# All eight experts written out in TensorE's program, in place of a two-round loop over four of them

**Trace summary.** The page is one execution under the profiler, slowest core; times in us unless marked ns, Lnnn a source line. Parts: engine busy times, 40 slices in busy tenths (PEclk is TensorE's granted clock), DMA queues, the critical chain, the costliest instruction groups (busy, mean ns, idle before and its releaser), DMA issues.

```text
span 492.7 us, 15132 instructions
## 1 busy us (share of the span) xinstructions
PE 427.8 (87%) x5194; PEld 384.0 (78%) x5195; DVE 279.9 (57%) x582; ACT 216.3 (44%) x363; POOL 235.1 (48%) x275
## 2 busy tenths in 40 slices
PE   0678879898988989999999999964999997999980
PEld 0456657677744889999999999964999997999970
DVE  2788889897359265656565656543255555333320
ACT  5613556455650045454545454533255555233320
POOL 5758777767764676652343324333143244213121
PEclk9999989899998699999999999988899999999995
DMA  8995441100022536456523452342415412111120
GB/s 284 329 404 162 150 161 43 43 21 23 21 68 104 204 99 212 110 175 155 149 50 109 138 149 53 109 141 32 143 23 149 141 21 24 13 21 12 20 23 11
DMA packets 18239, 53.00 MB, mean 108 GB/s; under 512 B 2888, under 2 KB 11464, under 8 KB 16110
## 3 DMA queue, kind: packets, MB, share of 16 engines
q1 hardware_dynamic: 9532, 36.92, 21.5%
q0 software_dynamic: 8240, 14.03, 14.5%
q10 hardware_dynamic: 432, 1.57, 0.9%
HBM read 45.83 MB, written 8.91 MB: 111 GB/s over the span
## 4 chain that ended last, share of the span: by engine, by line
PE 57%; issue 4%; DVE 2%; ACT 1%; DMA 1%; ACTq 1%; POOL 0%; DVEq 0%; POOLq 0%
PE bank L1453 37%; PE bank L1463 16%; PE bank L1440 2%; DVE area_h L1201 1%; PE bank L1431 1%; PE bank L1243 1%; DMA out<-area_n,idx_end 1%; DVE area_h L1206 1%; PE bank L1426 1%; ACT w_hi L696 0%; POOL out L627 0%; ACT area_h L794 0%; ACTq L696 0%; ACT area_n L809 0%; ACTq L311 0%
## 5 line engine op out<-in xcount | busy, mean ns | idle before, releaser
L1453 PE MATMUL bank<-area_h,w_hi 128*128 128x128 f16 x2240 | 197.3, 223 | 15.7 <-issue 14.4
L1453 PEld LDWEIGHTS bank<-area_h,w_hi 128*128 128x128 f16 x2240 | 155.3, 100 | 18.7 <-issue 15.5
L1453 PE MATMUL bank<-area_h,w_lo 128*128 128x128 f16 x1120 | 156.8, 222 | 0.0
L1463 PE MATMUL bank<-w_hi,area_h 128*128 128x256 f16 x560 | 103.3, 273 | 0.5 <-DVE area_h L1206 0.5
L800 ACT ACTIVATE area_h<-area_h 128x512 f16<-128x512 f32 x70 | 44.1, 630 | 121.7 <-DVE area_h L1201 104.6
L1453 PEld LDWEIGHTS bank<-area_h,w_lo 128*128 128x128 f16 x1120 | 88.1, 100 | 0.0
L1018 DVE SCALAR_TENSOR_TENSOR w_lo<-staged,w_hi (+1 forms) x64 | 60.9, 988 | 44.0 <-ACT w_hi L696 44.0
L1463 PE MATMUL bank<-w_lo,area_h 128*128 128x256 f16 x280 | 76.4, 273 | 0.0
L614 POOL DMA_INDIRECT out<-area_n,idx_now x33 | 56.5, 1711 | 27.1 <-POOL area_n L608 27.1
L606 POOL COPY idx_now<-scatter_i 128x1 int32 (+1 forms) x33 | 10.2, 309 | 116.1 <-DMA out<-area_n,idx_now 116.1
L1201 DVE SCALAR_TENSOR_TENSOR area_h<-bank,area_h 128x512 f32<-128x512 f32 x70 | 48.0, 686 | 26.7 <-PE bank L1453 26.7
(11 more groups left out here) (197 smaller groups left out, 550.9 us busy)
## 6 DMA issues: line engine op xcount, KB each, us to landing
staged<-in_moe_w SPq DMA_DIRECT2D x16, 1536.0 KB, 7.3
c_rows<-w_lo SPq DMA_DIRECT2D x8, 256.0 KB, 2.2
area_h<-in_x SPq DMA_DIRECT2D x1, 1536.0 KB, 18.9
area_x<-in_x_cols SPq DMA_DIRECT2D x5, 256.0 KB, 2.6
w_lo<-in_int_w ACTq DMA_DIRECT2D x1, 768.0 KB, 7.0
w_hi<-in_mlp_w SPq DMA_DIRECT2D x1, 768.0 KB
area_x<-in_x_cols SPq DMA_DIRECT2D x1, 768.0 KB, 21.2
area_x<-c_rows,gather_i POOLq DMA_INDIRECT x40, 3.5
```

Source lines behind the costliest of these rows:

```text
L1453: last = mm(ps[:, f * P:(f + 1) * P], part[:, col:col + P], rows[:, xp * KC + k, :], start=(i == 0), stop=(i == 3 * KC - 1))
L1463: last = mm(y, hid[:, f, :], w[:, at:at + D], start=(f + i == 0), stop=(f == FC - 1 and i == 2))
```

**Timings so far.**

- time, median of 3 runs: 494.09 us (492.73 to 494.88)
- profiled execution: 494.44 us, span 492.7 us
- TensorE matmul busy in the span: 427.8 us (87%)
- weight load of TensorE, VectorE, ScalarE, GpSimd busy: 384.0, 279.9, 216.3, 235.1 us
- chain that ended last: TensorE 57% of the span, issue 4%
- gate and up matmuls (L1453): 2240 + 1120, mean 223 and 222 ns; idle before 15.7 us, of it 14.4 us "issue"
- DMA queue of kind instruction, q8: 25 packets, 0.41 MB

**Reference program.**

```python
x = x + _L0_ffn_ref(_L0_cond_ref(x, ...), router_w, router_b, gate_w, up_w, down_w)

def _L0_ffn_ref(x, router_w, router_b, gate_w, up_w, down_w):   # E=8, H=256, F=1024
    logits = jnp.einsum('bth,eh->bte', x, router_w) + router_b
    topv, topi = jax.lax.top_k(logits, 2)
    gates = jax.nn.softmax(topv, axis=-1)
    def body(acc, inputs):
        e, gw, uw, dw = inputs
        w = jnp.sum(gates * (topi == e), axis=-1)
        h = jax.nn.silu(jnp.einsum('bth,fh->btf', x, gw)) * jnp.einsum('bth,fh->btf', x, uw)
        y = jnp.einsum('btf,hf->bth', h, dw)
        return (acc + y * w[..., None], None)
```

**Modification.** The run-time loop of two rounds is gone: TensorE's program now has the code of all eight experts one after the other, each with its own first slot and its own run-time loop over further slots. The table is read at constant places in place of places worked out from the round. The other engines' programs are the same.

```diff
-            def next_expert(first_slot, e, buf):
-                pe.wait_ge(lo_split, e * NPC + NPC)
-                slot(first_slot, buf, (buf - 1) % NBUF)
-
-            def load_last(four, buf, least, most):
-
-                return pe.value_load(ctl[0:1, ds(four * NBUF + (ENDS + 1 + buf), 1)], min_val=least, max_val=most)
+            def load_last(e):
+
+                return pe.value_load(ctl[0:1, ENDS + 1 + e:ENDS + 2 + e], min_val=e, max_val=NSLOT - E + e)
+
+            def expert(e, before, last):
+
+                if e > 0:
+                    pe.wait_ge(lo_split, e * NPC + NPC)
+                    slot(before + 1, e % NBUF, (e - 1) % NBUF)
+                with pe.If(before + 1 < last):
+                    with pe.Fori(before + 2, last + 1) as s:
+                        slot(s, e % NBUF, e % NBUF)
...
-            with pe.Fori(0, E // NBUF) as four:
-                before = load_last(four, -1, -1, NSLOT - 2)
-                last = load_last(four, 0, 0, NSLOT - 2)
-                for buf in range(NBUF):
-                    with pe.If(before + 1 < last):
-                        with pe.Fori(before + 2, last + 1) as s:
-                            slot(s, buf, buf)
-                    if buf + 1 < NBUF:
-                        following = load_last(four, buf + 1, 0, NSLOT - 2 if buf + 2 < NBUF else NSLOT - 1)
-                        next_expert(last + 1, four * NBUF + (buf + 1), buf + 1)
-                    else:
-                        with pe.If(four < E // NBUF - 1):
-                            next_expert(load_last(four, buf, 0, NSLOT - 2) + 1, four * NBUF + NBUF, 0)
-                    before, last = last, following
-            last = pe.value_load(ctl[0:1, ENDS + E:ENDS + E + 1], min_val=E - 1, max_val=NSLOT - 1)
+            before = pe.value_load(ctl[0:1, ENDS:ENDS + 1], min_val=-1, max_val=-1)
+            for e in range(E):
+                last = load_last(e)
+                expert(e, before, last)
+                before = last
             for h in range(2):
                 slot_down(last, h, (E - 1) % NBUF, ps_y_last)
```

**Forecast.** The prediction took TensorE to bound the expert stage: 6.99 us of idle time plus 1.75 us of clock, together 8.7 us, off 494.09 gave 485.4 us; it predicted 485.2 us, range 478 to 489.

**After the run.** The kernel now needs 2.4% less time.

The changed kernel takes 482.77 us (median of 4 runs, 480.58 to 483.85) against 494.26 us (492.73 to 494.88): a ratio of 0.9758, 95% interval 0.9728 to 0.9787, so 11.5 us or 2.4% faster. The profiled execution took 483.75 us, with a span of 482.0 us (492.7 before).

What follows compares the result with a forecast made beforehand.

Steps and rivals of the forecast that it cites:

- TensorE sets the end in this stage: Expert stage: TensorE's matmuls busy 118.00 of 118.00 us (205 to 323 us), so its idle time comes off almost in full.
- The stop of 6.99 us and 1.75 us of clock go away: One slot after the first stop: read as the loop's jump back; removing it saves 6.99 + 1.75 us, together 8.7 us.
- The other two stops are skips over the loop of an expert with a single slot: TensorE's stops of 4.27 and 3.16 us at slot starts: read as jumps over single-slot experts' loops, remaining in the new code.
- The first stop may belong to the loop's If and go with it: Alternative for the 4.27 us stop: it goes too, with a like loss of clock, giving about 479.5 us.
- The other two stops get no term in the sum, as if they stayed as they are: Stops of 4.27 and 3.16 us: their skips remain in the new code, so the sum counts no change for them.
- The way to the other side: Stops are weight waits, or 6.99 us returns at the longer code's forward skips: about 494 us; chance 0.08 for the same.

**Why the prediction came out as it did.**

The prediction was 485.2 us (its sum gave 485.4) with a range of 478 to 489 and 0.88 for faster; the kernel takes 482.77 us, 11.5 us less than before.

**The main cause** is the jump back that the loop made between its rounds. In the kernel before, TensorE stood still for 6.99 us one slot behind expert 4's first, and its next 48 matmuls took 4.43 us in place of 2.68 us; in the changed kernel that slot follows without a gap and its 48 matmuls take 2.68 us. That is 8.74 us of the 10.7 us by which the profiled spans differ. The cause is the jump and not the rest of the loop: with the loop's computed table reads and its If put back around all eight experts, but with one round, no stop came back at this place (484.99 us). With a jump back and a skip put into the changed kernel at a place that had been free of stops, TensorE stood still there for 4.39 us and the kernel took 490.27 us.

The Trainium skill (Runtime: NRT & Kernel Launch, Instruction fetch mechanics) states that code is brought in ahead in order, in blocks of 256 instructions, and that a jump to code outside the blocks at hand waits for a fetch. The traces agree. The DMA queue q8, of kind "instruction", carries only packets of 16,384 bytes: 25 in the kernel before and 21 in the changed one; 24 and 21 when the code of both is moved 36 matmuls on; 23 with the jump and skip put into the changed kernel. They are taken here to be TensorE's code, since only its program differs between these kernels, and since none comes for 69 us (228.9 to 297.9 us of the changed kernel) while TensorE goes round the loop of one slot. Two of them landed within the stop of 6.99 us, the second at 342.78 us, and TensorE went on at 345.42 us. (Times of single packets are from the packed traces.)

**TensorE sets the end in this stage**: held. It is busy for 118.00 of 118.00 us between 205 and 323 us before and after, and the balance of its stops (-10.59 us) accounts for the difference of the spans (10.7 us).

**The stop of 6.99 us and 1.75 us of clock go away**: held; no stop is left there and its 48 matmuls take 2.68 us, together 8.74 us. Of the 1.75 us some 0.17 us is the restart and not the clock: behind a stop of 1.40 us in the changed kernel, at a granted clock of 1.00, the same 48 took 2.85 us.

**The other two stops are skips over the loop of an expert with a single slot**: held. Experts 3 and 6 have one slot each, and the stops lie just behind them. The profile of the changed kernel names VectorE's split of the low weights (DVE w_lo L1018) as what ended one of them, but 44 pieces of weights were ready where 40 were needed. Code that never runs, put behind an If at two places that had been free of stops, made new stops there of 5.66 and 3.41 us. When the expert stage's code was moved 36 matmuls on, with nothing else changed, both stops vanished and the kernel took 476.35 us in its one run. These stops too are waits for code: of the 16 at a skip or within the slot behind it, in all eight traces, 14 ended 2.28 to 2.96 us after a packet of q8 had landed, and two 1.46 and 1.50 us after, whether they lasted 0.28 or 5.70 us.

**The first stop may belong to the loop's If and go with it** (the prediction's case of about 479.5 us): it did not. That stop was 5.61 us without the If and 5.70 us with the If put back.

**The other two stops get no term in the sum, as if they stayed as they are**: this step failed. The first grew from 4.27 to 5.61 us and lost 0.70 us more of clock, together +2.04 us; the second fell from 3.16 to 1.40 us and lost nothing of clock any more, together -3.39 us. Their sum, -1.35 us, with -0.50 us at the first slot, is what the forecast of 8.7 us lacked in the profiled spans; the remaining 0.8 us up to the medians' 11.5 us is less than the spread of the runs (3.3 us). The length of a skip's stop depends on where its code lies in the program, and the change moved the two skips, from 30 and 15 instructions behind a multiple of 256 to 18 and 57. What differs is when the packet is started: in the five stops of 5.12 to 5.70 us it was 1.86 to 2.42 us after TensorE had stopped, in the six of 0.28 to 1.40 us 1.86 to 3.17 us before. That the two changes largely cancelled is luck: with the same kernel's code moved 36 matmuls on, its 476.35 us lie below the range.

**The way to the other side**, stops that are no jumps or that come back elsewhere: it did not happen, neither in the change nor in the placement that was meant to swap the stops. With the code of the changed kernel moved 108 matmuls on, it stopped for 4.71 and 2.69 us at the same two experts' starts and took 484.78 us. But placement weighs as much as the change: the kernel before, with its loop and its code moved 36 matmuls on, took 481.34 us, as little as the changed kernel. Its two skip stops were gone but for 0.28 us and 0.49 us within the next slot, and the jump back still stopped it for 3.89 us and slowed the next 48 matmuls by 1.80 us. So the jump back costs 5.7 to 8.7 us, by where the code lies; with the same shift in both kernels the change is worth 481.34 - 476.35 = 5.0 us, the latter from a single run on another chip.

What stays open is the rule that leads from a jump's place to the start of its packet, and so to its stop.

**What to carry to other kernels.**

When an engine stands still at "issue" behind a run-time loop or If, count the jumps that are taken there and look whether the stops follow them. A stop that vanishes when unrelated code ahead is made longer, as the two of 5.61 and 1.40 us did here, is likely one of the program and not of the data. A name that the profile gives for such a stop can be that of the last event before it: check by counting whether what was waited for had long been there. Writing out a loop saves the far jump, but judge such a change by more than one placement of the code, for here 36 extra matmuls ahead of the loop (a ratio of 0.9756) were worth as much as the change itself (0.9758). The packets of the instruction queue, counted on the page, tell whether code was brought in more often: 25 before the change, 21 after it.

**What the runs showed of the hardware.**

- A far jump of TensorE stopped it for 3.89 to 6.99 us, and a skip for anything between nothing and 5.70 us. The stop at a skip over eight copies of a slot's code (3.41 us) was no longer than the one at a skip over two (5.66 us). The jump back inside a loop over one copy of a slot, about 262 instructions, cost nothing: 118.00 of 118.00 us busy across such loops.
- Code came in packets of 16,384 bytes, which took 0.9 to 1.8 us each, and TensorE went on 2.28 to 2.96 us after one had landed at 14 of the 16 stops at skips.
- The stop costs more than itself. Behind stops of 2.69 to 6.99 us the next 48 matmuls took 4.2 to 5.3 us in place of 2.68 us; behind stops of 0.28 to 1.40 us at a slot's start they took 2.85 us, with no clock lost (granted 1.00 from 406.70 to 409.60 us in the changed kernel, against 0.63 from 345.40 to 349.90 us in the kernel before). In the 16.5 us from the stop at expert 4 on, the granted clock of the changed kernel was 0.79 in the mean, and 1.00 in the 118 us ahead of it:

```profile
323.50:340.00 16.50, 10.89 (x134) 10.56 (x134) 5.19 (x8) 4.49 (x7) 4.29 (x6) 0.79 0.37 91
```
